# Pair operands of a second-order interaction: read from a periodic row list in DRAM instead of transposed and selected on chip

**Trace summary.** One profiled execution on the slowest core, in us unless ns is written; L12 is line 12 of the kernel. 1 busy time (PEld: TensorE's weight loads), 2 busy tenths in 40 slices (PEclk: granted clock), 3 DMA queues, 4 the chain that ended last, 5 costly groups with the idle time before them and its releaser, 6 DMA issues.

```text
span 1005.2 us, 16560 instructions
## 1 busy us (share of the span) xinstructions
PE 799.5 (80%) x4544; PEld 656.1 (65%) x4544; DVE 687.8 (68%) x1058; ACT 585.5 (58%) x1084; POOL 653.1 (65%) x628
## 2 busy tenths in 40 slices
PE   0047577888888898988988888887898889898997
PEld 0023366676767777777867676766676777787775
DVE  5037776776878686878788768777686868795211
ACT  1034566475847575757566656756484748575643
POOL 7777777777777777777777777777777775000000
PEclk9998688988998999999899999998898999999999
DMA  6023231424242324242332324242424232322000
GB/s 208 7 53 76 50 92 40 106 61 95 71 94 70 90 69 97 69 92 73 67 89 65 89 67 94 60 101 48 96 70 94 69 89 70 87 69 40 4 5 0
DMA packets 59020, 72.55 MB, mean 72 GB/s; under 512 B 18642, under 2 KB 29266, under 8 KB 58811
## 3 DMA queue, kind: packets, MB, share of 16 engines
q1 hardware_dynamic: 38970, 66.61, 24.8%
q0 software_dynamic: 19968, 5.15, 5.4%
HBM read 10.87 MB, written 0.01 MB: 11 GB/s over the span
## 4 chain that ended last, share of the span: by engine, by line
POOL 64%; issue 20%; PE 9%; DMA 3%; DVE 1%; ACT 1%; SPq 1%; POOLq 0%; DVEq 0%; ACTq 0%
POOL X L358 64%; DMA Z<-LEFT 2%; PE bank L739 2%; PE bank L689 1%; PE bank L690 1%; PE bank L691 1%; PE bank L705 1%; PE bank L698 1%; PE bank L699 1%; PE bank L700 1%; DVE ZL L543 1%; SPq L307 0%; PE bank L753 0%; PE bank L692 0%; DMA X<-tbl,idx 0%
## 5 line engine op out<-in xcount | busy, mean ns | idle before, releaser
L358 POOL DMA_INDIRECT X<-tbl,idx x624 | 652.9, 1046 | 192.2 <-issue 189.9
L490 ACT ACTIVATE ZH<-Z 128x512 fp32r<-128x512 f32 (+1 forms) x448 | 280.7, 628 | 175.9 <-DVE Z L589 157.0
L543 DVE TENSOR_TENSOR ZL<-Z,ZH 128x512 fp32r<-128x512 f32 x384 | 265.1, 690 | 20.0 <-ACT ZH L490 18.0
L664 PE MATMUL bank<-ZH,W0H 128*128 128x512 f32 x384 | 225.8, 588 | 11.2 <-DVE ZL L543 10.9
L589 DVE TENSOR_TENSOR Z<-LEFT,Z 128x512 f32<-128x512 f32 x192 | 133.6, 696 | 114.9 <-DMA Z<-LEFT 113.2
L739 PEld LDWEIGHTS bank<-G,W 128*128 128x128 f32 x1248 | 172.8, 198 | 33.5 <-ACT G L409 18.8
L589 DVE TENSOR_TENSOR Z<-LEFT,bank 128x512 f32<-128x512 f32 (+1 forms) x256 | 173.5, 678 | 22.3 <-PE bank L650 13.7
L739 PE MATMUL bank<-G,W 128*128 128x128 f32 x1248 | 177.2, 283 | 10.3 <-ACT G L409 10.3
L665 PE MATMUL bank<-ZL,W0H 128*128 128x512 f32 x384 | 161.3, 420 | 0.0
L666 PE MATMUL bank<-ZH,W0L 128*128 128x512 f32 x384 | 160.6, 418 | 0.0
L409 ACT ACTIVATE G<-bank 128x320 f32<-128x320 f32 x256 | 107.9, 431 | 7.5 <-PE bank L771 6.0
(11 more groups left out here) (71 smaller groups left out, 817.6 us busy)
## 6 DMA issues: line engine op xcount, KB each, us to landing
Z<-LEFT SPq DMA_DIRECT2D x64, 216.0 KB
Z<-LEFT SPq DMA_DIRECT2D x64, 162.0 KB
XB<-X SPq DMA_DIRECT2D x128, 80.0 KB
X<-tbl,idx POOLq DMA_INDIRECT x624
Z<-LEFT SPq DMA_DIRECT2D x64, 156.0 KB
Z<-LEFT SPq DMA_DIRECT2D x64, 100.0 KB
Z<-LEFT SPq DMA_DIRECT2D x64, 94.0 KB
Z<-LEFT SPq DMA_DIRECT2D x64, 40.0 KB
```

Of the source, the lines that this page charges most:

```text
L358: nc.gpsimd.indirect_dma_start(out=X[:, s, f * D:(f + 1) * D], out_offset=None, in_=tables[f], in_offset=bass.IndirectOffsetOnAxis(ap=idx[ ...
L490: A(ZH[0:rows(j), j, :], Z[0:rows(j), BUFFER[k % len(BUFFER)], :], ACT.Copy).then_inc(zh_done, 1)
L543: TT(ZL[:, j, :], Z[:, BUFFER[k % len(BUFFER)], :], ZH[:, j, :].bitcast(F32), ALU.subtract).then_inc(zl_done, 1)
L664: MM(out, W0H[:, j, :], ZH[:, s, :], start=(j == 0), stop=False)
```

**Timings so far.**

| | us |
|---|---|
| time, median of 3 runs | 1004.85 (1004.47 to 1010.8) |
| profiled execution: span | 1005.2 |
| TensorE matmul busy | 799.5 (80%) |
| VectorE busy | 687.8 (68%) |
| GpSimd busy | 653.1 (65%) |
| ScalarE busy | 585.5 (58%) |

**Reference program.**

```python
e = jnp.stack([tbl_0[ids[:, 0]], ..., tbl_38[ids[:, 38]]], axis=1)      # (2048, 39, 16)
for W in (W0, W1):                                                       # h starts as e
    Wr = W[:, :, 0].reshape(Hout, 39, Hk)
    h = jnp.einsum('bfd,bqd,hfq->bhd', e, h, Wr)
    outs.append(h)
z = jnp.sum(jnp.concatenate(outs, axis=1), axis=2)                       # (2048, 256)
h = jnp.concatenate([z, dense_ctx], axis=1)
h = jnp.maximum(h @ W_top1 + b_top1, 0.0)
h = jnp.maximum(h @ W_top2 + b_top2, 0.0)
y = h @ W_top3
```

**Modification.** The gathered rows of a tile are written to a DRAM buffer `xq` feature by feature (a tile's feature is a row of 2048 floats, 128 samples x 16). A second DMA, from DRAM to DRAM, repeats the 39 rows three times, so the list has period 39 and 156 rows. All left and right operands are then plain loads of 117 (the last block 78) consecutive list rows, starting at another offset for each block, in half tiles of 64 samples (1024 columns): 14 slots per tile, nine buffers `Z` for right operands. VectorE multiplies two SBUF operands in place. The bf16 split, the transposes, the selecting matmuls and the copies that drain them are gone. The blocks `XB` of layer 1 also pass through DRAM (`xp`): the split rows are written there and read back. Loops are unrolled. Below is the core of the diff; what the removed parts of the kernel before did is in the section on it.

```diff
-            def move(t, k):
-                c, j = k // PT, k % PT
-                if j == min(SHIFT):
-                    sp.wait_ge(left_drained, CH * t + c + 1)
-                    sp.sem_inc(moves_begun, 1)
-                at_least(sp, zl_done, SLOTS * t + k + 1 - AGO[k % len(AGO)])
-                up = SHIFT[j]
-                sp.dma_start(Z[0:P - up, BUFFER[k % len(BUFFER)], :], LEFT[up:P, c % 2, :]).then_inc(moved[j], 16)
-                sp.dma_start(Z[P - up:P, BUFFER[k % len(BUFFER)], :], LEFT[0:up, c % 2, :]).then_inc(moved[j], 16)
...
-            def turn_x(t, n, part):
-                                               X3[:, d, :, :].rearrange("p s f -> p (s f)"), IDB[:, :])
-            def select_left(c, cc, n):
-                MM(ring[LEFT_BANK][:, :], SEL[:, NPICK, :], XT[:, n % 2, :, DG * cc:DG * cc + DG],
-            def select_right(t, n, k):
-                MM(ring[BANK[j]][0:rows(j), :], SEL[:, PICKED.index(j), 0:rows(j)],
...
+LROT = (0, 1, 2)
+OFF = (4, 7, 10, 13, 16, 19, 0)
+J = len(OFF)
+FULL = 3 * F
+ROWS = (FULL,) * (J - 1) + (2 * F,)
+PERIODS = 4
+QROWS = PERIODS * F
+NS = NU * J
+NZ = 9
+NH = 3
+LAG = 2
...
         def _(sp):
+            def load_idx(t):
+                sp.dma_start(idx[:, t % 2, :], ids_v[t, :, :]).then_inc(idx_ready[t % 2], 16)
+            def write_rows(t):
+                sp.wait_ge(gathered[t % 2], 16 * F * (t // 2 + 1))
+                sp.dma_start(xq[t, 0:F, :].rearrange("f (b d) -> b f d", d=D),
+                             X[:, t % 2, :].rearrange("p (f d) -> p f d", d=D)).then_inc(xq_written, 16)
+                if t + 2 < NT:
+                    load_idx(t + 2)
+            def repeat_rows(t):
+                sp.wait_ge(xq_written, 16 * (t + 1))
+                once = xq[t, 0:F, :].rearrange("f c -> (f c)").rearrange("(k n) -> k n", k=16)
+                more = xq[t, F:QROWS, :].rearrange("(o f) c -> o (f c)", f=F).rearrange("o (k n) -> k o n", k=16)
+                sp.dma_start(more, once.unsqueeze(1).broadcast_to((16, PERIODS - 1, F * P * D // 16))).then_inc(xq_ready, 16)
+            def load_left(u):
+                t, c = u // 2, u % 2 * COLS
+                at_least(sp, z_done, J * (u - 1))
+                for k, a in enumerate(LROT):
+                    sp.dma_start(LEFT[F * k:F * k + F, u % 2, :],
+                                 xq[t, a:a + F, c:c + COLS]).then_inc(left_loaded[u % 2], 16)
+            def load_right(n):
+                u, j = n // J, n % J
+                t, c = u // 2, u % 2 * COLS
+                at_least(sp, zl_done, n - NZ + 1)
+                sp.dma_start(Z[0:ROWS[j], n % NZ, :],
+                             xq[t, OFF[j]:OFF[j] + ROWS[j], c:c + COLS]).then_inc(right_loaded[n % NZ], 16)
+            def write_split(t):
+                sp.wait_ge(xs_low, t + 1)
+                for s in range(2):
+                    sp.dma_start(xp[t, :, :, s, :, :].rearrange("e d g f -> g e d f"),
+                                 XS[:, s, :, :].bitcast(F32)).then_inc(xp_written, 16)
+            def load_blocks(t):
+                sp.wait_ge(xp_written, 32 * (t + 1))
+                at_least(sp, g_filled, GT * t)
+                for e in range(NB):
+                    sp.dma_start(XB[D * e:D * e + D, :, e, :, :].bitcast(F32),
+                                 xp[t, e, :, :, :, :]).then_inc(xb_loaded, 16)
...
+            write_rows(0)
+            repeat_rows(0)
+            sp.wait_ge(s_topl, 2)
+            sp.wait_ge(xq_ready, 16)
+            for n in range(NS):
+                u, j = n // J, n % J
+                t, s = n // (2 * J), n % (2 * J)
+                if j == 0:
+                    load_left(u)
+                load_right(n)
+                if s == 10:
+                    write_split(t)
+                if s == 11 and t + 1 < NT:
+                    write_rows(t + 1)
+                if s == 2 and t >= 1:
+                    load_blocks(t - 1)
+                if s == 13 and t + 1 < NT:
+                    repeat_rows(t + 1)
+                    sp.wait_ge(xq_ready, 16 * (t + 2))
...
+            for t in range(NT):
+                pool.wait_ge(idx_ready[t % 2], 16 * (t // 2 + 1))
+                at_least(pool, xq_written, 16 * (t - 1))
+                at_least(pool, xs_low, t - 1)
...
+            def high(n):
+                j = n % J
+                act.wait_ge(z_done, n + 1)
+                at_least(act, z_used, n - NH + 1)
+                A(ZH[0:ROWS[j], n % NH, :], Z[0:ROWS[j], n % NZ, :], ACT.Copy).then_inc(zh_done, 1)
+            def high_x(t):
+                act.wait_ge(gathered[t % 2], 16 * F * (t // 2 + 1))
+                at_least(act, xp_written, 32 * t)
+                A(XS[:, 0, :, 0:F], X[:, t % 2, :].rearrange("p (f d) -> p d f", d=D), ACT.Copy).then_inc(xs_high, 1)
...
+            def multiply(n):
+                u, j = n // J, n % J
+                if j == 0:
+                    dve.wait_ge(left_loaded[u % 2], 48 * (u // 2 + 1))
+                dve.wait_ge(right_loaded[n % NZ], 16 * (n // NZ + 1))
+                z = Z[0:ROWS[j], n % NZ, :]
+                TT(z, LEFT[0:ROWS[j], u % 2, :], z, ALU.mult).then_inc(z_done, 1)
...
+            def low(n):
+                j = n % J
+                dve.wait_ge(zh_done, n + 1)
+                at_least(dve, z_used, n - NH + 1)
+                TT(ZL[0:ROWS[j], n % NH, :], Z[0:ROWS[j], n % NZ, :], ZH[0:ROWS[j], n % NH, :].bitcast(F32),
+                   ALU.subtract).then_inc(zl_done, 1)
+            def low_x(t):
+                dve.wait_ge(xs_high, t + 1)
+                TT(XS[:, 1, :, 0:F], X[:, t % 2, :].rearrange("p (f d) -> p d f", d=D),
+                   XS[:, 0, :, 0:F].bitcast(F32), ALU.subtract).then_inc(xs_low, 1)
...
+            def layer1(n):
+                u, j = n // J, n % J
+                pe.wait_ge(zl_done, n + 1)
+                    at_least(pe, h_drained, u - 1)
+                r = slice(0, ROWS[j])
+                for c in range(COLS // NCOL):
+                    cols = slice(c * NCOL, (c + 1) * NCOL)
+                    out = acc[u % 2][:, cols]
+                    MM(out, W0H[r, j, :], ZH[r, n % NH, cols], start=(j == 0), stop=False)
+                    MM(out, W0H[r, j, :], ZL[r, n % NH, cols], start=False, stop=False)
+                    last = MM(out, W0L[r, j, :], ZH[r, n % NH, cols], start=False, stop=(j == J - 1))
+                last.then_inc(z_used, 1)
+            def turn_h(u):
+                pe.wait_ge(h_drained, u + 1)
+                at_least(pe, g_drained, NG * u)
+                for g in range(NG):
+                    last = nc.tensor.transpose(turn[:, g * HID:(g + 1) * HID], H[:, g * P:(g + 1) * P], IDF[:, :])
...
```

More of the change, by code:

```diff
@@ L39 @@
 HID = 128
-DG = 4
-CH = D // DG
-NCOL = DG * P
+FX = F + 1
 NB = 8
[L44 to L54, removed]
+HB = 64
+NU = B // HB
+COLS = HB * D
+NCOL = 512
+NG = HB // NB
+GT = P // NB
+LROT = (0, 1, 2)
[9 more added lines that the diff above has]
+LAG = 2
+HT_AT = (4, 3)
+G_AT = ((5, 5, 6, 6, 7, 7, 8, 8), (4, 4, 5, 5, 6, 6, 7, 7))
+L2_AT = (8, 9, 10, 11, 12)
+L2_END = (9, 18, 27, 33, 39)
+OUT1_AT = 9
+LAST = NS + 13
 TOP1, TOP2 = 512, 256
@@ L57 @@
 BC = 512
+NC = B // BC
+HH, LH, HL = 0, 32, 64
 DROWS = HL + DENSE
[L61 to L93, removed]
[4 rows of a table removed]
[L98 to L151, removed]
@@ L154, in at_least, with dlrm @@
+UNITS = 7
+MLP_SLOT = {NS + 3: (0, 1), NS + 4: (2, 3), NS + 5: (4, 5), NS + 6: (6, 7), NS + 7: (8, 9),
+            NS + 8: (10, 11), NS + 9: (12, 13), NS + 10: (14, 15), NS + 11: (16, 17), NS + 12: (18, 19),
+            NS + 13: (20,)}
+MLP_IN = NS + 3
 def at_least(engine, semaphore, value):
-    if not isinstance(value, int) or value > 0:
+    if value > 0:
         engine.wait_ge(semaphore, value)
-def dlrm(nc, ids, tables, sel, ident, w0a, w0b, w1t, wt1, b1, wt2, b2, wt3, denset, y):
+def dlrm(nc, ids, tables, xq, xp, ident, w0a, w0b, w1t, wt1, b1, wt2, b2, wt3, denset, y):
@@ L210, in dlrm @@
+        YS = Z[0:1, (NS + 3) % NZ, 0:BC]
+        ZTH = ZH[:, 2, :].rearrange("p (a n) -> p a n", a=2)
+        ZTL = ZL[:, 2, :].rearrange("p (a n) -> p a n", a=2)
+        M1H = ZH[:, 0:2, :].rearrange("p r (a n) -> p (r a) n", a=2)
+        M1L = ZL[:, 0:2, :].rearrange("p r (a n) -> p (r a) n", a=2)
         WT1H = W0H[:, :, :].rearrange("p (q a) h -> p q (a h)", q=2)
         WT1L = W0L[:, :, :].rearrange("p (q a) h -> p q (a h)", q=2)
-        YS = X[0:1, 0, 0:BC]
-        bank = [ctx.enter_context(nc.psum_tensor(f"bank{n}", [P, NCOL], F32)) for n in range(8)]
@@ L215, in dlrm @@
[L215 to L235, removed]
+        acc = [ctx.enter_context(nc.psum_tensor(f"acc{n}", [P, COLS], F32)) for n in range(2)]
+        turn = ctx.enter_context(nc.psum_tensor("turn", [P, COLS], F32))
+        gl = ctx.enter_context(nc.psum_tensor("gl", [P, NCOL], F32))
         idx_ready = [sem(f"idx_ready{s}") for s in range(2)]
@@ L245, in dlrm @@
```

(240 more changed lines are left out.)

407 lines of the change are left out of this document (64 added, 343 removed), and 4 rows, old and new, of the table LEFT_OF_ROW.

**After the run.** Change in run time: +23.8%.

The changed kernel takes 1245.55 us (median of 4 runs, 1242.16 to 1249.37) against 1005.41 us of the kernel before in the same comparison: a ratio of 1.2378, 95% interval [1.2329, 1.2427]. It is 24% slower. The profiled execution has a span of 1247.7 us.

The account below looks back on a forecast made before the run. GpSimd's gathers were taken to bound the kernel: last gather at 848 us, plus 20 for DRAM passes, 41 for pair work and 77 for the tail, makes 986; with 2 for start-up 988 us, range 955 to 1050.

Parts of the forecast that it names:

- the change keeps all 624 gathers: GpSimd's gathers: their number stays, so they take 845 us as before, 52.8 us per tile, the last landing at about 848 us.
- The rival that was named: DMA engines: 64-byte writes and the repeated list saturate them, 57 us per tile, end about 1060 us; slower by over 1%: 0.30.
- The forecast of 40 to 50 us of DMA per tile: DMA queues: operand loads plus copies through DRAM take 40 to 50 us per tile, close to the limit, not over it.
- VectorE's forecast of at most 41 us per tile: VectorE: 30 operations of 1024 columns per tile, at no more than twice 690 ns, 41 us, under the gathers' 52.8 us.
- three passes through DRAM: After the last gather: the tile goes out, is repeated and comes back, each pass 3.4 to 7 us, about 20 us.
- the last tile's pair work: After the three passes through DRAM: VectorE's operations for the last tile, at most 41 us.
- 77 for the rest: After the last pair work: tail of layer 1 and the MLP, the same 77 us as before, counted from about 926 us.
- the 2 us of start-up: Start of the kernel: 2 us added to the sum of 986 us.

**Why the prediction was wrong.**

It forecast 988 us (955 to 1050), 52% for faster. The kernel became 24% slower, by a mechanism that the prediction did not name.

**The step that failed: "the change keeps all 624 gathers", so they take the same 845 us.** The gathers were rightly seen as what bounds the kernel, and their number is the same. Their pace is not. A gather from GpSimd takes about 0.94 us when VectorE lets it, but one that begins while VectorE runs an operation with both inputs in SBUF mostly waits, usually until that operation ends and sometimes until a whole unbroken stretch of them ends. In the changed kernel one gather in 14 of the 16 tiles takes 13.32 us and some 80 more are held for about 1 us; the last gather lands at 1071.85 us instead of about 848. This is the main cause: when both VectorE operations of a slot took their second operand from a constant in PSUM (which leaves the products out), at the same duration and the same DMA traffic, the gathers fell from 877.9 to 593.5 us and the time from 1245.55 to 1010.63 us (ratio to the kernel before 1.0026 instead of 1.2378). With the product's operand alone moved to PSUM, one run took 1130.92 us and the gathers 753.3 us. Counted over the traces of both kernels and all six runs, 1002 gathers took 1.1 us or more: every one of them overlaps a VectorE operation with two SBUF inputs, and no gather that meets none took over 1.09 us.

The Trainium skill bears on this in "SBUF — State Buffer", section "Who interferes with whom": a VectorE instruction with two SBUF inputs contends with a GpSimd instruction that reads SBUF, because its second input comes through a read interface that the two engines share. The traces agree, as the gathers take their row numbers from the SBUF tile `idx`: up to 13.32 us with two SBUF inputs, at most 1.8 us when products and rests had one.

**What in the change brings it: longer holds, not more of them.** 129 gathers took 1.1 us or more before and 140 after, but these lasted 1.37 us on average before and 3.00 us after. Over the 0.945 us of a free gather that is 54 us before and 287 us after: 180 us of it in 15 long holds, 108 us in 125 short ones. Two properties of the change lengthen them. One is width: a held gather mostly waits for the rest of the operation that it meets, and operations grew from 512 columns (0.69 us) to 1024 (1.22 us). The other is the unbroken stretch: before, four of seven products per chunk read PSUM, and stretches of operations with two SBUF inputs ended after 2.0 us; after, right operands wait in nine SBUF buffers, and VectorE runs for 17.1 us without a gap in nearly every tile. It does so because its operands come in bunches, as its waits in the changed kernel show (total us, times, longest):

```profile
DVE Z L379 <- DMA Z<-xq: 367.5, 39, 50.4
```

Neither property carries the loss alone. With operations of 512 columns, the changed kernel still took 1221.88 us: short holds shrank to 41 us, long ones made up 219 us. With a pause behind every product, no gather took over 3.1 us, and the kernel still took 1193.93 us: 216 us went into short holds. Nor does the number of such operations: with all products of the kernel before read from SBUF, it went from 1007.48 to 1010.94 us (ratio 1.0038), with operations of 512 columns and stretches of at most 6.3 us. That narrow operations in short stretches would also cure the changed kernel is likely from this, but not shown.

**The rival that was named was the wrong one.** It said that small writes and repeated rows would saturate the DMA engines. Writing the same bytes to DRAM in runs of 2.5 KB cut the packets from 190,808 to 51,544 and left the time at 1256.82 us. The forecast of 40 to 50 us of DMA per tile was right: 52.6% and 4.7% of 1247.7 us are 715 us, 44.7 us per tile. That the rival's time of 1060 us pointed the right way, to slower, is luck: it came from another mechanism. The prediction did not ask what VectorE's new operands do to GpSimd, although a mean gather of 1046 ns beside 0.94 us for the quickest in the trace of before was a sign of it.

**VectorE's forecast of at most 41 us per tile** was sound: 605.0 us over 16 tiles is 37.8 us.

**The tail was mis-sized too.** Behind the last gather the prediction put 20 us for three passes through DRAM, 41 for the last tile's pair work and 77 for the rest. VectorE's first product and last rest of the last tile in the changed kernel, two waits in between, and VectorE's last piece of pair work in the kernel before:

```profile
1088.62 1.23 DVE L379 TENSOR_TENSOR Z<-LEFT,Z 117x1024 f32<-117x1024 f32 x1 [3.68 <-DMA Z<-xq]
1096.71 0.60 PE L484 MATMUL turn<-XB,HTH 128*128 128x320 f32 x1 [24.09 <-DMA XB<-xp]
1102.40 1.23 DVE L385 TENSOR_TENSOR ZL<-Z,ZH 117x1024 fp32r<-117x1024 f32 x1 [9.73 <-ACT ZH L271]
1141.70 2.42 DVE L385 TENSOR_TENSOR ZL<-Z,ZH 117x1024 fp32r<-117x1024 f32 x2
...
911.64 0.68 DVE L541 TENSOR_TENSOR ZH<-Z,ZH 12x512 fp32r<-12x512 f32 x1
```

The passes took 16.8 us (1071.85 to 1088.6), the pair work 55.5 us (to 1144.1), the rest 103.6 us. With the 224 us of the gathers this adds up: 224 - 3 + 14.5 + 26.6 less the 2 us of start-up is 260 us, the distance from 988 to 1247.7. Of the 26.6 us, about 16 are a misreading of the trace of before: there pair work ended at 912.3 us and not at 926, so 92.9 us follow it and not 77 (nor the 79 that 1005 less 926 gives). With 93 the prediction's own sum is 1004 us: the gain that it forecast came from this mark. The pair work is longer than 41 us because VectorE waits in it; TensorE waits 24.1 us for the blocks `XB` from DRAM, until 1096.7 us, and VectorE then waits 9.7 us for a rounding of ScalarE. Why the rest is some 11 us longer than before was not tried.

**Without the hold there was still no gain.** With both second operands from PSUM the kernel took 1010.63 us, not 988: inside the range that was forecast, but no faster than the kernel before (ratio 1.0026, interval 0.9986 to 1.0067). In that trace GpSimd waits 42.8 us for the split rows `XS`, and the DMA passes are on the chain of waits, of which GpSimd makes up only 11% of the span:

```profile
DMA 32%; PE 26%; POOL 11%; SPq 11%; issue 9%; DVE 6%; ACT 6%; DVEq 0%; ACTq 0%; POOLq 0%
DMA XB<-xp 12%; POOL X L261 11%; DMA xq<-X 11%; DMA xq<-xq 8%; SPq L199 6%; DVE ZL L388 4%; PE acc L467 3%; PE acc L469 3%; PE acc L468 3%; PE turn L488 3%; SPq L186 3%; PE turn L489 2%; PE turn L490 2%; ACT XS L279 2%; DVE Z L382 2%
```

So the order of the one queue that issues all loads probably sets the pace here: out, repeated, back, and the `XB` blocks behind them. This is read from the trace and not shown; no run took these passes away.

**What to carry to other kernels.**

Where GpSimd's gathers bound a kernel, a change of VectorE's operands is a change of the gathers: look at each gather's time beside VectorE's operations, and ask which of these read two SBUF tiles, how long one of them lasts and how long they run without a pause. An operand from PSUM costs VectorE nothing here (1215 against 1219 ns) and leaves the gathers alone. Work taken off VectorE, ScalarE and TensorE gave nothing here, as GpSimd bound the kernel; ask first whether the engine that binds it keeps its pace. And when a sum has a tail, mark its start by the same event before and after.

**What the hardware did that was not expected.**

- When a gather begins decides whether it is held. In the eight traces 865 gathers began 0.06 us or more after the start of a VectorE operation with two SBUF inputs, with at least 0.30 us of it left: 860 took 1.1 us or more, and 757 of them ended 0.82 us (within 0.04 us) after the end of that operation. Of the 362 that began within 0.03 us of such an operation's start, 304 took under 1.1 us. So engines that fall into step lose little: with all products from SBUF in the kernel before, gathers and pairs of operations of 512 columns were often both 1.25 us apart, and of the 163 gathers that began in stretches over 4 us 132 took under 1.1 us. This is counted from the traces; no run varied it alone.
- A hold can last over many instructions: 13.31 to 13.32 us in 14 tiles, over eleven operations that follow without a gap, and up to 15.3 us with 512 columns. It ends about 0.8 us after the stretch. But in the same stretch the gather at 639.01 us got in at the first boundary between two operations and the one at 641.28 us did not, though both began 0.06 us after the start of an operation. What decides between a short and a long hold is open.
